# Closing an attention layer: norms for two chunks at once, and the work behind a chunk's sum one turn later

**Trace summary.** The page is one execution under the profiler, slowest core; times in us unless marked ns, Lnnn a source line. Parts: engine busy times, 40 slices in busy tenths (PEclk is TensorE's granted clock), DMA queues, the critical chain, the costliest instruction groups (busy, mean ns, idle before and its releaser), DMA issues. The chain is left out here.

```text
span 1634.5 us, 40258 instructions
## 1 busy us (share of the span) xinstructions
PE 1363.3 (83%) x12202; PEld 748.7 (46%) x12205; DVE 1086.5 (66%) x2429; ACT 867.0 (53%) x1382; POOL 699.3 (43%) x1300
## 2 busy tenths in 40 slices
PE   3759999999988659889477799999999975789981
PEld 2323333433333638778333243333434335578771
DVE  5757999899985762222276799899988947522223
ACT  2436777777767113333243377777777740333333
POOL 5412322323222627777574132322323234477774
PEclk9869999999999559999767699999999985699996
DMA  4943222222234201111359222221222331011126
GB/s 127 316 155 112 69 72 63 70 63 70 72 107 109 79 6 49 51 50 51 90 191 312 66 80 64 64 73 59 76 65 63 93 91 54 18 52 50 50 51 165
DMA packets 146063, 143.86 MB, mean 88 GB/s; under 512 B 21136, under 2 KB 130896, under 8 KB 145744
## 3 DMA queue, kind: packets, MB, share of 16 engines
q1 hardware_dynamic: 134576, 122.71, 24.7%
q0 software_dynamic: 9216, 18.89, 4.1%
q10 hardware_dynamic: 2208, 1.51, 0.3%
HBM read 71.47 MB, written 70.78 MB: 87 GB/s over the span
## 5 line engine op out<-in xcount | busy, mean ns | idle before, releaser
L424 DVE TENSOR_REDUCE ways<-aa_ring 128x2 f32<-128x512 f32 (+2 forms) x540 | 340.5, 685 | 64.6 <-PE aa_ring L380 21.8
L424 DVE TENSOR_REDUCE ways<-ab_ring 128x2 f32<-128x512 f32 (+2 forms) x558 | 351.6, 685 | 45.6 <-PE ab_ring L373 27.5
L902 ACT ACTIVATE ab_prob<-ab_st 128x1024 f32<-128x1024 f32 (+3 forms) x384 | 294.8, 808 | 80.8 <-PE ab_st L947 76.2
L902 ACT ACTIVATE aa_prob<-aa_st 128x1024 f32<-128x1024 f32 (+3 forms) x384 | 294.9, 808 | 79.1 <-PE aa_st L947 74.5
L864 POOL TENSOR_SCALAR_AFFINE_SELECT aa_prob<-aa_prob 128x512 f32<-128x512 f32 x128 | 81.8, 639 | 302.5 <-ACT aa_prob L902 302.5
L864 POOL TENSOR_SCALAR_AFFINE_SELECT ab_prob<-ab_prob 128x512 f32<-128x512 f32 x128 | 81.3, 635 | 280.2 <-ACT ab_prob L902 280.2
L965 PE MATMUL aa_pv<-aa_prob,v 128*32 128x512 f32 (+3 forms) x1536 | 160.2, 506 | 1.3 <-POOL aa_prob L864 0.8
L965 PE MATMUL ab_pv<-ab_prob,v 128*32 128x512 f32 (+3 forms) x1536 | 158.6, 502 | 1.4 <-POOL ab_prob L864 0.9
L943 PE MATMUL aa_st<-qL,kL 48*128 48x512 bf16 (+3 forms) x768 | 133.3, 331 | 15.6 <-DMA kS<-kS_parts 5.9
L943 PE MATMUL ab_st<-qL,kL 48*128 48x512 bf16 (+3 forms) x768 | 133.7, 331 | 6.4 <-ACT ab_mrow L886 4.1
L947 PE MATMUL ab_st<-qS,kS 48*128 48x512 bf16 (+3 forms) x768 | 132.1, 327 | 0.0
(11 more groups left out here) (364 smaller groups left out, 2413.4 us busy)
## 6 DMA issues: line engine op xcount, KB each, us to landing
qL<-qL_parts SPq DMA_DIRECT2D x124, 96.0 KB
kL<-kL_parts SPq DMA_DIRECT2D x124, 96.0 KB
attention_rows<-aa_oT SPq DMA_DIRECT2D x32, 256.0 KB, 2.0
attention_rows<-ab_oT SPq DMA_DIRECT2D x32, 256.0 KB, 2.0
qS<-qS_parts SPq DMA_DIRECT2D x124, 48.0 KB
kS<-kS_parts SPq DMA_DIRECT2D x124, 48.0 KB
w<-in_w SPq DMA_DIRECT2D x2, 2048.0 KB, 8.9
xnT<-attention_rows SPq DMA_DIRECT2D x8, 512.0 KB, 5.7
```

The costliest lines, as they stand in the source:

```text
L424: self.nc.vector.tensor_reduce(dst, src, AX.X, ALU.max).then_inc(free, 1)
L902: nc.scalar.activation(prob[u % PBUF][:, ROWG * x:ROWG * (x + 1), 0:n], st[bank][:, :, 0:n], ACT.Exp, scale=SCALE).then_inc(st_free, 1)
```

**Timings so far.**

| what | value |
|---|---|
| median of 3 runs | 1628.85 us (1628.47 to 1628.85) |
| the profiled execution | 1636.23 us |
| its span | 1634.5 us |
| first sum onto x in stage oa begins | 528.58 us |
| last search of logits in stage oa begins | 574.62 us |
| first sum onto x in stage ob begins | 1334.59 us |
| busy, share of the span | PE 83%, DVE 66%, ACT 53%, POOL 43% |
| sum onto x in stage oa (L1116), 7 of its 8 | 4.7 us, 676 ns each |

**Task.**

```python
def _layernorm(x, axis=-1, eps=1e-05):
    m = jnp.mean(x, axis=axis, keepdims=True)
    v = jnp.var(x, axis=axis, keepdims=True)
    return (x - m) / jnp.sqrt(v + eps)

# end of an attention layer: output projection, added to x
x = x + ctx @ wo
# start of the experts
xf = _layernorm(x).reshape(N, D)
logits = xf @ router_w.T
top_vals, top_idx = jax.lax.top_k(logits, 2)
```

**Modification.** In `close_attention` the norm now takes a span of two chunks: `begin` does the statistics of eight tiles and makes eight seeds per partition, on odd turns, and `root` works on eight roots, four times per stage instead of eight. The scaling of a chunk (by VectorE and by GpSimd), its transposes and its logits come one turn later than before. GpSimd does its scaling ahead of the root of a turn, and the two late products of the attention output in turn 4.

```diff
-        norm = Norm(nc, ctx, tag, x, xn, xnT, ident, one_and_half, banks=2, span=1)
+        norm = Norm(nc, ctx, tag, x, xn, xnT, ident, one_and_half, banks=2, span=2)
...
-        LAGGING = 3
+        LAGGING = 4
...
-                if 0 <= n - 2 < N:
-                    norm.turn(pe, n - 2)
+                if 0 <= n - 3 < N:
+                    norm.turn(pe, n - 3)
                 if 0 <= n - LAGGING < N:
                     m = n - LAGGING
                     pe.wait_ge(norm.copied, m + 1)
...
-            for n in range(N + 1):
-                if n >= 1:
-                    norm.root(pool, n - 1)
-                    norm.help(pool, n - 1)
-                if n == 3:
+            for n in range(N + 2):
+                if n >= 2:
+                    norm.help(pool, n - 2)
+                if n % 2 and n < N:
+                    norm.root(pool, n // 2)
+                if n == 4:
                     for last in (N - 2, N - 1):
                         results.scale(pool, nc.gpsimd, last)
...
-                    norm.begin(dve, n)
+                    if n % 2:
+                        norm.begin(dve, n // 2)
                 if 0 <= n - LAGGING < N:
                     for i in range(9):
                         top_of(n - LAGGING, i)
-                if 0 <= n - 1 < N:
-                    norm.finish(dve, n - 1)
+                if 0 <= n - 2 < N:
+                    norm.finish(dve, n - 2)
                 if n == 1:
                     results.invert(dve, B - 1, B)
```

**Effect.** The edit hardly moved the run time (+0.41%).

The change makes the kernel slower: 1636.59 us (median of 6, 1633.92 to 1639.81) against 1629.06 us (median of 6, 1628.47 to 1631.09). The ratio is 1.0041, with a 95% interval of 1.0027 to 1.0054, or 4.4 to 8.8 us more.

The account below looks back on a forecast made before the run. VectorE was taken to set the pace in both stages; per stage about 6 us removed and 8.6 us added, net 2.5 us longer, two stages 5 us: 1633.7 us, slower by 0.3%, range 1630.8 to 1637.5.

Parts of the forecast that it names:

- norm work: statistics, aggregation, seeds: VectorE in both attention-layer closings: seeds made four times instead of eight, four pairs saving about 3.0 us per stage.
- waits for roots: VectorE waiting for GpSimd's root: 2.5 us of waits go per stage; some 1.9 us comes in turn 2.
- waits for logits, less the small waits of before: VectorE, per stage: turns 4 and 6 wait 2.0 us each, the extra turn 2.7 us; some 0.5 us small waits go.
- GpSimd's late products: Risk on the long side: these products may overlap VectorE's scaling and stretch it; no size given.
- The strongest way to the other side: TensorE at full clock shortens each of five logits waits per stage by 0.7 us: 1626.7 us; faster by over 0.2%: 0.05.
- the sparser bursts: TensorE's short bursts in these stages become sparser, so the forecast thought little of a full clock; no size given.

**Why the prediction was right, and what it sized too small.**

**The main cause.** The change made the kernel 7.5 us slower because VectorE, which sets the pace in the two stages that close an attention layer, waits for logits 13.5 us in a stage instead of 6.4 (13.1 instead of 6.4 in the second). The logits of a chunk stand in TensorE's program behind the transposes of the next chunk, and those wait for the scaling that VectorE has just done, so VectorE gets logits 2.7 us after its scaling. The statistics of every turn used to cover that time. With statistics on odd turns alone, turns 4 and 6 wait 2.58 and 2.19 us, and the extra turn at the end, which the later logits bring, waits a further 2.7 us. (A turn is one pass of an engine's loop; while chunks are left, it begins with one chunk's sum.) With the logits put ahead of the transposes, the changed kernel took 1620.97 us (ratio to before 0.9946, interval 0.9929 to 0.9963), with 5.1 us of these waits in the first stage; about 1 us of the gain in that stage is a scaling that no longer runs beside GpSimd's products. The same swap in the kernel before gave 1626.48 us. So the change costs 7.95 us over the two stages in the one order and gains 2.26 us in the other. The Trainium skill says, in "TensorE: Matmul & The Clock Gate", section "Step-by-step: what each phase is for", that TensorE may pull weight loads ahead but keeps matmuls in program order; the traces agree: the logits start 0.90 us behind the transposes' start (558.09, 558.99) although their data had been there since 554.37.

**Forecast and measurement.** Slower by 0.3%, 1633.7 us, with 1630.8 to 1637.5 as the range, was forecast; 1636.6 us was measured. A stage was to grow by 2.5 us and grew by 3.9 (46.53 to 50.44). In the table each operation of VectorE counts from its start to the start of the next, less the wait in front of that next one, so that the terms of a stage add up to its growth; all are in us.

| term | forecast, a stage | first stage | second stage |
|---|---|---|---|
| norm work: statistics, aggregation, seeds | -3.0 | -3.87 | -3.96 |
| waits for roots | -0.6 | -0.43 | +0.74 |
| waits for logits, less the small waits of before | +6.2 | +7.10 | +6.70 |
| scaling | 0 | +1.05 | +0.46 |
| second sum waits for its projection | 0 | +0.28 | +0.28 |
| rest | 0 | -0.22 | -0.18 |
| sum | +2.6, put down as 2.5 | +3.91 | +4.04 |

- *Norm work of two chunks in one call saves 3.0 us.* From the start of the statistics to the end of the seeds, the first eight tiles took 2.91 us (524.40 to 527.31); the first four had taken 1.88. Over the first stage the eight calls of before took 15.53 us and the four of after 11.66. Right, and too small by 0.9 us.
- *The waits for GpSimd's roots, 2.5 us, go, and one of 1.9 us comes.* In the first stage they went (0.79 and 1.70 us before) and one of 2.06 us came, in turn 2. Right there. In the second stage only 1.33 us had been there to go (0.79 and 0.54), and 2.07 came, so the term had the wrong sign; the forecast took one stage for both.
- *Turns 4 and 6 wait 2.0 us each for logits, the extra last turn 2.7 us.* Measured 2.58, 2.19 and 2.71 us. With small waits of before gone, the net was 7.1 us where 6.2 had been put down. Right in its mechanism; turn 4 was sized too small. Its copy begins 0.50 us after the logits' end in the trace (538.80 to 539.30), where turn 6 has 0.10; why is open, and in the second stage both turns wait 2.18.
- *GpSimd's late products, of the last attention output with its softmax sums, may stretch a scaling.* This was named only as a risk on the long side and had no place in the sum. It is the largest term left out: the scaling of turn 4 took 2.07 us in place of 0.84. In the second stage it took 2.46 us, but there it had been stretched before as well, to 1.79. With the products held back until the scaling was done it took 0.84 us and the kernel 1633.61 us. The change had put the two beside each other; in the first stage of the kernel before, the products began at 544.25, when most of the scaling of 543.63 to 544.47 was over.
- *The second sum waits for its projection.* Not in the sum: 0.28 us a stage. With no statistics between the first two sums, the second comes before TensorE is done.

The direction and its mechanism were forecast. That the time fell inside the range is in part luck: the stretch that was left out and the saving that was too small by 0.9 us a stage lie on opposite sides. With the saving as forecast, by an estimate from these rows, the kernel would have taken some 1638.4 us, above the range.

**The strongest way to the other side** was that TensorE would run its short bursts at the full clock. It did not: from 521 to 573 us, the first stage after, the granted clock was 0.58 of full speed, nearer to the lower of its two levels (1.2 GHz), and from 527 to 575 us before it was 0.60. The kernel before had some fast bursts (a weight load for logits took 192 ns at the least); in the changed one every such load took 332 ns or more. That the sparser bursts are what kept it low, as the forecast argued, no run isolates.

**Whether the later turn by itself is what costs.** It is not. With norms for one chunk at a time and everything else a turn later, the kernel took 1630.93 us, ratio 1.0007 (0.9994 to 1.0021), and 0.9 us more in a stage. In the first stage the extra wait at the end (2.7 us) is about paid by the waits for roots that go (2.5 us), and the 0.9 us that are left are less than what two small operations beside GpSimd's products took too long (1.3 us). The other 3.0 us of a stage come once chunks are paired and every other turn has nothing to hide the wait for TensorE, with the stretched scaling among them. A first form of that run, which guarded a buffer by one more wait of VectorE on GpSimd, took 1634.75 us and would have pointed the other way; its trace showed 2.0 us of that very wait in a stage.

**Middle and tail.** With the logits first in turns 0 to 7 only, a stage took 46.10 us, and with them first in all turns 43.22; the changed kernel has 50.44. So the order is worth 4.3 us in the middle turns and 2.9 in the tail.

**What to carry to other kernels.**

Before work is merged on the engine that sets the pace, ask what it hid: a turn left without it shows the latency of whatever that engine waits for next. If that wait ends behind another engine's step that needs newer data, put the step with the older data first; here that alone turned the change from a loss of 7.95 us over two stages into a gain of 2.26, each against a kernel before with the same order. And an experiment that adds a wait to stay free of races should be read for that wait before its time is used.

**What the runs showed of the hardware that was not expected.**

- Three VectorE scalings of 128x128 took 0.84 us by themselves and 2.07 and 2.46 us beside two GpSimd products of 128x512 with both operands in SBUF; of the three in the first stage the shortest took 332 ns and the longest 1297 ns, about as long as one product (1262 ns). Statistics of eight tiles beside the same products, in the kernel that holds these back, took 1.65 us, and 1.64 without them. The Trainium skill, "SBUF — State Buffer", section "SBUF: two separate sides", says that VectorE in a 2-port mode and GpSimd take a shared port pair as a lock for a whole instruction, and that the other fully blocks. One scaling of 1297 ns and an untouched statistics operation agree with that; that the scaling ran in such a mode and the statistics did not is not seen in a trace.
- The same can strike an operation of almost no size. With the later turn alone and three buffers, the seed operations of 128x4, of 0.17 us otherwise, took 0.52 and 1.12 us beside the products (they began at 546.24 and 546.87 us, the products ran from 545.46 to 547.96).
- Root operations on 128x8 took as long as on 128x4 (202 and 199 ns): between these two sizes GpSimd's time went by the instruction, not by the elements.
